# A fused decoder layer: the PV products of two attention stages in one block of the TensorE stream

## The edit

`output_stage(n)` gave stage (n-4)/2 in every even step from 4 to 34. `output_stages(n)` gives two stages, (n-4)/2-1 and (n-4)/2, in the steps 6, 10, 14, ..., 34, and none in the steps between. The stages with even numbers so run two steps later. TensorE's stream, VectorE's copies to `O` and the list of banks all follow this function. Nothing else changes; buffers, waits and values computed are the same.

```diff
-def output_stage(n):
-    return [(n - PV_LAG) // 2] if n % 2 == 0 and 0 <= n - PV_LAG < NU else []
+def output_stages(n):
+
+    k = (n - PV_LAG) // 2
+    return [k - 1, k] if n % 4 == 2 and 0 <= k < NS else []
...
-        out += [("o", k) for k in output_stage(n)]
+        out += [("o", k) for k in output_stages(n)]
...
-                for k in output_stage(n):
+                for k in output_stages(n):
 
                     dve.wait_ge(s["pv_full"], k + 1)
...
-                for k in output_stage(n):
+                for k in output_stages(n):
                     stage_outputs(k)
```

## What the kernel has to compute

```python
q, k, v = ((x @ W).reshape(b, s, HEADS, DIM_HEAD).transpose(0, 2, 1, 3) for W in (Wq, Wk, Wv))
scores = jnp.einsum('bhqd,bhkd->bhqk', q * scale, k * scale)
weights = jax.nn.softmax(scores, axis=-1)
out = jnp.einsum('bhqk,bhkd->bhqd', weights, v)        # "PV"
x = _layernorm(x + out.transpose(0, 2, 1, 3).reshape(b, s, HEADS * DIM_HEAD) @ Wo)
```

## Baseline

| quantity | value |
|---|---|
| time, median of 3 (lowest to highest) | 247.53 us (246.9 to 247.6) |
| the profiled execution: time, span | 247.48 us, 245.7 us |
| TensorE matmul busy | 225.0 us, 92% of the span |
| VectorE busy | 180.9 us, 74% |
| ScalarE busy | 135.5 us, 55% |
| GpSimd busy | 109.7 us, 45% |
| PV matmuls (L1103): first to last start | 22.6 to 140.7 us, 256 matmuls, 17.5 us busy |
| O copies (L867) | 16, median 680 ns each |
| granted TensorE clock, mean | 0.994 of full speed |

### One profiled run, no edit

One profiled execution on the slowest core, in us unless ns is written; L12 is line 12 of the kernel. 1 busy time (PEld: TensorE's weight loads), 2 busy tenths in 40 slices (PEclk: granted clock), 3 DMA queues, 4 the chain that ended last, 5 costly groups with the idle time before them and its releaser, 6 DMA issues.

```text
span 245.7 us, 6467 instructions
## 1 busy us (share of the span) xinstructions
PE 225.0 (92%) x2360; PEld 203.0 (83%) x2360; DVE 180.9 (74%) x473; ACT 135.5 (55%) x467; POOL 109.7 (45%) x160
## 2 busy tenths in 40 slices
PE   6889999999989899998778998999999999999991
PEld 6778888989979788887567887998898988999991
DVE  2488777797677976666984798865899567868864
ACT  3479467667565576781555432564544665444550
POOL 2566598557935375323453012441134322422433
PEclk9999999999999999999999999999999999999997
DMA  5994020368620033040033030330000000000000
GB/s 152 337 424 201 26 74 22 98 138 249 150 68 3 0 102 98 4 93 9 1 94 104 3 95 9 102 100 0 3 3 25 5 0 3 1 24 0 0 25 23
DMA packets 17704, 17.61 MB, mean 72 GB/s; under 512 B 3262, under 2 KB 16072, under 8 KB 16712
## 3 DMA queue, kind: packets, MB, share of 16 engines
q1 hardware_dynamic: 16808, 16.66, 23.0%
q10 hardware_dynamic: 864, 0.53, 0.9%
HBM read 11.69 MB, written 5.25 MB: 69 GB/s over the span
## 4 chain that ended last, share of the span: by engine, by line
PE 52%; DVE 16%; DMA 14%; SPq 4%; issue 4%; POOL 4%; ACT 3%; POOLq 0%; ACTq 0%; DVEq 0%
PE bank L1272 9%; PE bank L1027 6%; PE bank L1028 6%; PE bank L1029 5%; DMA q_rows<-QT 5%; PE bank L1033 4%; DMA QP<-q_rows 4%; PE bank L1077 4%; PE bank L1116 4%; DMA QP<-MXT 3%; SPq L421 3%; PE bank L1249 3%; PE bank L1103 3%; DVE NMX L826 2%; ACT EX L653 2%
## 5 line engine op out<-in xcount | busy, mean ns | idle before, releaser
L653 ACT ACTIVATE EX<-bank,NMX 128x128 f32<-128x128 f32 x128 | 45.7, 369 | 39.0 <-DVE NMX L848 39.0
L512 POOL TENSOR_TENSOR EX<-EX,RCP 128x512 f32<-128x512 f32 x32 | 33.4, 1043 | 35.4 <-DVE RCP L948 35.2
L631 ACT ACTIVATE SG<-bank 128x512 f32<-128x512 f32 x32 | 19.1, 597 | 37.4 <-PE bank L1029 37.3
L1272 PE MATMUL bank<-WD,HT 128*128 128x128 f32 x256 | 35.1, 280 | 0.6 <-DVE HT L902 0.3
L523 POOL TENSOR_TENSOR Z<-WY,Z 128x256 f32<-128x256 f32 x27 | 19.7, 729 | 34.0 <-ACT WY L646 34.0
L874 DVE SCALAR_TENSOR_TENSOR SG<-SG,bank 128x512 f32<-128x512 f32 x32 | 21.9, 683 | 15.9 <-ACT SG L631 15.8
L1272 PEld LDWEIGHTS bank<-WD,HT 128*128 128x128 f32 x256 | 31.2, 191 | 1.9 <-issue 1.2
L909 DVE COPY PTs<-bank 128x512 f32<-128x512 f32 x32 | 22.0, 688 | 12.8 <-PE bank L1033 12.8
L826 DVE TENSOR_REDUCE NMX<-bank 128x4 f32<-128x512 f32 x32 | 21.8, 682 | 6.7 <-PE bank L1158 6.6
L653 ACT ACTIVATION_READ_ACCUMULATOR EX<-bank,NMX 128x1 f32 x128 | 26.5, 207 | 0.0
L679 ACT ACTIVATE E<-bank 128x512 f32<-128x512 f32 x32 | 17.5, 593 | 13.0 <-PE bank L1232 12.9
(11 more groups left out here) (160 smaller groups left out, 594.6 us busy)
## 6 DMA issues: line engine op xcount, KB each, us to landing
k_rows<-KT SPq DMA_DIRECT2D x12, 192.0 KB, 4.0
KP<-k_rows SPq DMA_DIRECT2D x4, 576.0 KB
q_rows<-QT SPq DMA_DIRECT2D x12, 192.0 KB, 2.5
QP<-q_rows SPq DMA_DIRECT2D x4, 576.0 KB
RAWG<-in_L_ffn_gate_w SPq DMA_DIRECT2D x1, 1024.0 KB, 8.3
RAWU<-in_L_ffn_up_w SPq DMA_DIRECT2D x1, 1024.0 KB, 10.8
WD<-in_L_ffn_down_w SPq DMA_DIRECT2D x1, 1024.0 KB, 10.4
WV<-in_L_attn_Wv SPq DMA_DIRECT2D x1, 512.0 KB, 7.2
```

Source lines behind the costliest of these rows:

```text
L512: g.tensor_tensor(e, e, RCP[:, n % 4, :, None].broadcast_to([P, HU, P]), ALU.mult).then_inc(s["p_norm"], 1)
L653: ins = a.activation(EX[:, n % 3, j * P:(j + 1) * P], bank[S_BANK[n % 3]][:, j * P:(j + 1) * P], ACT.Exp, bias=NMX[:, n % 4, j:j + 1], acc ...
L1272: ins = mm(to[:, h2 * D:(h2 + 1) * D], HT[:, f % 2, i, h2 * P:(h2 + 1) * P], WD[:, e, i, :], start=i == 0, stop=i == 1)
```

## Measured

Slower: a run takes 0.69% more time than it did.

The kernel became slower: 249.46 us (median of 13 executions, 247.13 to 252.64) against 247.53 us, a ratio of 1.0069 with an interval of 1.004 to 1.0099. The prediction was 246.7 us, faster.

The account below looks back on a forecast made before the run. TensorE was taken as the limit in the attention stages, apart from DMA waits. Early pairs -0.6 us, first window about -0.4, second about -0.2, third +0.4 summed to -0.8 us, or 246.7 us, range 245.3 to 248.4 us.

Parts of the forecast that it names:

- TensorE is the limit in the attention stages, with few gaps: Attention stages: TensorE's records have few gaps, but it stands still for a DMA three times in the stretch read.
- A merge saves 0.3 us of tile changes: Eight PV blocks joining others: 0.2 us for leaving a block, 0.1 us for entering; 2.4 us at most over eight.
- The pairs ahead of the first window give 0.6 us: Paired PV blocks before the first DMA wait for cross-attention: -0.6 us.
- The first window gives 0.4 us, the second 0.2 us: First two DMA waits: the step after the projection loses a PV block and O copy; about -0.4 and -0.2 us.
- Paying 0.85 us or so behind a wait: PV block moved out of a DMA-wait window: TensorE only waits longer, and the block's 0.85 us is paid behind it.
- The third window costs 0.4 us: Third DMA wait: +0.4 us, as the double copy also hits a bank TensorE already waits 0.76 us for.
- The way to a slower kernel: All three windows DMA-bound, shortened norm worthless, 0.85 us paid each, less 0.6: +1.9 us, 249.4 us; slower by over 0.3%: 0.23.

## Review

### Why the prediction was wrong

The main cause of the loss is TensorE's granted clock. The changed kernel took PV blocks out of steps in which TensorE already waited, and its clock then fell in many executions to the lower of its two levels, 1.2 instead of 2.4 GHz, for some microseconds: 7 of 15 executions had a mean clock of 0.983 or less, and none of 42 of the kernel before. In the profiled execution the clock was 0.57 from 118 to 122 us and 0.64 from 136 to 140 us, and 1.00 in both stretches before the change. The second fall cost 1.56 us: from the wait for the DMA of the cross-attention's maxima to the next PV block it took 6.16 us. It took 4.60 us when one redundant value product (0.7 us of work) was put into the emptied step 32; that kernel took 247.93 us instead of 249.46, and 1.003 times the kernel before instead of 1.0069 times, a gain of 1.0 us. The first cost about 0.3 us: from the first value product of step 28 to the cross-attention product that waits for VectorE's copy to `O` it took 12.71 us (113.75 to 126.46), and 12.43 us (113.84 to 126.27) in a kernel with the same order there and no fall, the one that pairs only the last four stages. Together that is 1.84 us, and the two profiled spans differ by 1.8 us. That holds for this pair of executions. Over all executions the clock's share is not as well known: refilling step 32, or steps 28 and 32, won back 1.0 us of a loss of 1.7 us by the ratios, and the executions that kept their clock were still some 0.5 us behind.

The Trainium skill says the same of the mechanism, on the page "TensorE: Matmul & The Clock Gate", section "Part 1: The HAM clock gate (the "warmup" mystery)": half rate is the default state, and activity releases it. Its section "HAM oscillation — how this bites in real kernels" tells of matmuls that start cold behind each DMA wait; the 3.02 us for 32 PV matmuls behind a wait of 1.96 us, instead of 1.97 us, agree. The waits in that section's example are longer than any here; on what goes ahead of a fall these runs decide, and the longest gap ahead of the first fall was 1.57 us.

Point by point; a window is the stretch in which TensorE comes to wait for the DMA that brings queries or maxima of the cross-attention:

- *TensorE is the limit in the attention stages, with few gaps.* Right as an average, but the gaps were read only as places where time hides. Behind some of them the clock fell once they were made longer. This is the step that failed: the prediction has no term for the clock, and priced the waiting that the change adds at nothing, though the kernel itself opens with 64 matmuls on ones under the name `stay_warm`. The forecast missed by 2.76 us (249.46 against 246.7 us). By the profiled pair 1.84 us of that is the clock and the other 0.9 us the gain of 0.8 us that placement did not give; by the executions that kept their clock (below) it is about 1.4 us for the clock, and 1.3 us for placement, which lost 0.5 us instead of gaining 0.8.
- *A merge saves 0.3 us of tile changes, 2.4 us at most.* Right: 0.34 us for one, 2.04 us for two blocks against 1.90 us for a double one, and 0.32 instead of 0.12 us only once behind it.
- *The pairs ahead of the first window give 0.6 us.* Mis-sized: they gave 0.14 us, by the start of the projection in step 11 (46.95 against 47.09 us). The emptied step 4 made TensorE wait 0.67 us for the low part of the tokens from VectorE, and the token transposes of step 8 waited 0.28 us; it was not the limit there.
- *The first window gives 0.4 us, the second 0.2 us.* TensorE reached the first cross scores 1.20 us earlier (67.52 against 68.72 us) and 0.78 us earlier in the second (96.92 against 97.70 us). Behind each it paid the moved PV work: at the next projections the lead was 0.33 us (74.66 against 74.99 us) and then a lag of 0.09 us (110.23 against 110.14 us). Each time 0.87 us was paid. So by 110 us all that the merges had saved was given back. The mechanism was the one that was named, the size was too hopeful: -0.2 us for the first window and +0.4 us up to the end of the second. Of the latter 0.28 us was lost ahead of the window, where TensorE waited for ScalarE and VectorE: at the projection at 91.50 us the lead was only 0.05 us.
- *Paying 0.85 us or so behind a wait.* Right: in the kernel with only the last four stages paired, and with no fall, a lead of 0.36 us at the maxima's wait (134.92 against 135.28 us) had become a lag of 0.52 us at the last query transposes (153.18 against 152.66 us), 0.88 us. At the end only 0.1 us of it was left: the kernel before waits another 0.35 us for maxima at 166.63 us, and this one doesn't.
- *The third window costs 0.4 us, as the double copy hits a bank that TensorE already waits 0.76 us for.* Wrong in the reason that it names: that wait shrank to 0.32 us. What the third window cost by placement is the lag above, of which 0.1 us was left at the end; the two falls came on top.
- *The way to a slower kernel, all three windows bound by their DMA and the shortened norm worth nothing: 249.4 us.* The measured 249.46 us is this number by accident, since that way to it has no clock in it. The windows were bound, but the norm step did pay (the third window's norm ended on VectorE at 121.6 instead of 122.1 us), and at a clock of 0.993 and more the two executions of the changed kernel had a median of 247.48 us, against 246.99 us before. With only stages 0 to 11 paired it was 247.43 us (three executions), with only stages 12 to 15 247.46 us (three). So placement is left with some 0.5 us, by few executions; in the profiled spans it is 0.1 us (245.8 against 245.7 us, with only the last four stages paired and no fall).

What stays open: what decides in a single execution whether the clock falls. With the last four stages paired, TensorE was busy 2.42 of four and 2.31 of four microseconds ahead of the two places, as little as in the changed kernel, and the profiled execution kept its clock, while three of the ten executions of that kernel had a mean of 0.983 or less. At the first window the same program, with the same wait of 1.96 us and 1.88 and 1.87 us busy of the four ahead, lost its clock in one execution and kept it in another. Nor is it shown why the kernel with only stages 0 to 11 paired lost its clock near 129 us, where its order of work is that of before. And part of the scatter is not the clock: with both steps refilled and no fall, the profiled execution took 249.11 us, as the first transfer of the first window's queries took 4.56 us, and 3.33 us in the changed kernel's. How much of the median's loss comes from PV work that stands behind such a late transfer was not measured.

### What to carry to other kernels

Where TensorE waits for a DMA anyway, work in front of the wait may be worth more than its place: here 0.7 us of it, redundant at that, saved 1.56 us behind the wait in one execution and 1.0 us on average. Before moving or saving TensorE work there, look at the busy time of the stretch ahead of each wait beside the granted clock of the stretch behind it, and ask which waits the saving will lengthen. And compare the mean granted clock of many executions, not of one profile: the changed kernel's times scattered by 3.6 us where the old one's scattered by 1.7 us, and one profile could have shown two falls, one or none. Look at the arrival of the transfers in each profile too, as the first window's moved by 1.45 us (67.52 to 68.97 us) between two executions of the changed kernel.

### What the hardware showed unexpectedly

The clock fell without any long standstill: the longest gap ahead of the first fall was 1.57 us, with TensorE busy 2.33 of the four microseconds. A fall costs very different amounts: 1.56 us behind the maxima's wait, where TensorE set the pace and was busy for the whole 136 to 140 us, and about 0.3 us near 118 us, where VectorE was busy 3.95 of four microseconds. A third fall, behind the first window's wait, cost 1.56 us again. And adding 1.4 us of redundant matmuls in steps 28 and 32 took the kernel from 1.0069 to 1.0029 times the kernel before, while as many in steps 14 and 22 left it at 1.0079 (249.05 us, and 249.53 us without them on the same chip).
